# Who opens the gate: bank waits, step tables and one-hots of a counting stage, rearranged

### What does this kernel compute?

```
def _gcn_conv(x, src, dst, W, b, n):
    xw = x @ W
    deg = segment_sum(ones, dst, num_segments=n) + 1.0
    dinv = rsqrt(deg)
    msg = xw[src] * (dinv[src] * dinv[dst])[:, None]
    return segment_sum(msg, dst, num_segments=n) + (dinv * dinv)[:, None] * xw + b

h = relu(_gcn_conv(x, W1, b1)); h = relu(_gcn_conv(h, W2, b2))
x = layernorm(x + _gcn_conv(h, W3, b3))
h_neigh = x @ W_neigh
h_sparse = h_neigh * mask_of_top_k(h_neigh, 32)
neigh = segment_sum(h_sparse[src], dst) / maximum(deg_in, 1)[:, None]
x = layernorm(x + x @ W_self + neigh)
```

### Which lines change?

TensorE itself loads, for every 24 steps, a row of 30 values from one 32-bit table: 24 banks and 6 gates. Every four steps it waits for the count of free banks with the gate's register, kept at 1 or more by an operation on registers. SyncE's part and two semaphores go. The lo one-hots of four steps are made by one tensor-tensor comparison of VectorE, 125 columns by four steps, with the step as the inner index; GpSimd makes none. The weights of a step are then read with a stride of four elements. Tables are 32-bit and are finished once, after the third piece, instead of piece by piece; the table of ends that ScalarE reads is 32-bit too. W1p shares its memory with the lo one-hots. In the last layer the transposes and products of the last chunk come one group of source tiles later, and chunk 2 is summed in banks 4 and 5 ahead of the last source tiles, as chunks 0 and 1 are.

```diff
@@ -51,8 +50,12 @@
 NS = PIECES * PS
 BANKS = 8
 RING = 8
+LOS = 4
+LORING = 4
 GATE = 4
 LOADS = 32
+
+TURNS = 24
 NOWHERE = 32000
 ROUND = 1.5 * 2 ** 23
 BANK = 512
@@ -134,11 +137,12 @@
     S = SX[:, 0:XS0].bitcast(F32)
     X = SX[:, XS0:XS0 + NT * 2 * D]
     Xf = SX[:, XS0:].bitcast(F32).rearrange("p (t d) -> p t d", d=D)
+
+    steps_at = sb("steps_at", [1, NS // TURNS * 32], I32).rearrange("p (r c) -> p r c", c=32)
+    DG = sb("DG", [128, CT * TR], F32)
     W = sb("W", [128, HB, 2 * D], F32)
     W3 = sb("W3", [128, HB, D], F32)
-    W1p = sb("W1p", [128, HB, 2, D], F16)
     sums = sb("sums", [3 * NT, N], F16)
-    DG = sb("DG", [128, CT * TR], F32)
     B12 = sb("B12", [128, 2, D], F32)
     B3 = sb("B3", [128, D], F32)
     ident = sb("ident", [128, 128], F32)
@@ -150,8 +154,10 @@
     deg, dinv, sdeg, rdeg, rneigh = (tabs[0:TR, i, :] for i in range(5))
     rdeg1 = tabs[0:TR, 6, :]
     mhalf = tabs[0:TR, 5, :]
-    bank_at = sb("bank_at", [1, NS], I32)
-    lohot = sb("lohot", [128, RING, 128], F16)
+
+    lohot = sb("lohot", [128, LORING, 128, LOS], F16)
+
+    W1p = lohot.rearrange("p r c s -> p (r c s)")[:, 0:HB * 2 * D].rearrange("p (h a d) -> p h a d", h=HB, a=2)
     stats = sb("stats", [128, CT, 6], F32)
     mv = sb("mv", [128, CT, 2], F32)
     rstd = sb("rstd", [128, CT], F32)
@@ -176,14 +182,18 @@
     o += RING * KEYS
     iota_key = S.bitcast(F16)[:, o:o + KEYS]
     o += KEYS
-    iota_lo = S.bitcast(F16)[:, o:o + 126]
-    o += 126
-    steptab = SX[:, o:o + 4 * NS].bitcast(F32).rearrange("p (q s) -> p q s", q=2)
-    o += 4 * NS
+    iota_lo = S.bitcast(F16)[:, o:o + TR * LOS].rearrange("p (c s) -> p c s", s=LOS)
+    o += TR * LOS
+    steplo = SX[:, o:o + NS]
+    o += NS
+    stepkey = SX[:, o:o + 2 * NS].bitcast(F32)
+    o += 2 * NS
     assert o <= XS0, o
     NGATE = NS // GATE
-    gate_at = DG[0:1, 0:NGATE].bitcast(U16)[:, 0:NGATE]
-    ends_at = DG[0:1, NGATE:NGATE + NW // 2].bitcast(U16)[:, 0:NW // 2]
+    bank_at = steps_at[:, :, 0:TURNS]
+    gate_at = steps_at[:, :, TURNS:TURNS + TURNS // GATE]
+    ends_at = DG[0:1, 0:NW // 2].bitcast(I32)
+    assert NS % TURNS == 0
 
 
     o = 0
@@ -230,8 +240,7 @@
     s_tlo = sem("step_lo_columns_ready")
     s_tab = sem("step_tables_ready")
     s_hots = sem("step_one_hots_ready")
-    s_plo = sem("pool_lo_one_hots_ready")
-    s_go = sem("steps_may_go")
+    s_los = sem("step_lo_one_hots_ready")
     s_cnt = sem("step_counted")
     s_free = sem("window_banks_free")
     s_done = sem("window_pair_evacuated")
@@ -378,17 +387,6 @@
                     sp.dma_start(Xf[a:b, XA + 4 * g:XA + 4 * g + nt, :],
                                  tile_rows(x_t, 4 * g, nt)[a:b]).then_inc(s_xl, 16)
 
-
-            sp.wait_ge(s_tab, PIECES + 1)
-            for j0 in range(0, NGATE, LOADS):
-                n = min(LOADS, NGATE - j0)
-                _, free = nc.values_load_multi_w_load_instructions(
-                    gate_at[0:1, j0:j0 + n], engines=[mybir.EngineType.SP], min_val=1, max_val=NW,
-                    skip_runtime_bounds_check_because="windows are numbered from 0 to NW - 1")
-                for j in range(n):
-                    sp.wait_ge(s_free, free[j])
-                    sp.sem_inc(s_go, 1)
-
             sp.wait_ge(s_cnt, NSTEP)
             for c, a in ((0, wself), (1, wneigh)):
                 sp.dma_start(W4raw[:, :, c * D:(c + 1) * D], a.rearrange("(h p) d -> p h d", p=128)
@@ -504,21 +502,13 @@
             pool.sem_inc(s_pc, 1)
             link(pool.iota(iota_key, pattern=[[1, KEYS]], base=1, channel_multiplier=0,
                            allow_small_or_imprecise_dtypes=True))
-            link(pool.iota(iota_lo, pattern=[[1, 126]], base=0, channel_multiplier=0,
+            link(pool.iota(iota_lo, pattern=[[1, TR], [0, LOS]], base=0, channel_multiplier=0,
                            allow_small_or_imprecise_dtypes=True))
 
-            link(pool.memset(lohot[:, :, TR:128], 0.0))
+            link(pool.memset(lohot[:, :, TR:128, :], 0.0))
             for c, (p0, p1) in enumerate(((0, 32), (32, 64), (64, 128))):
-                link(pool.memset(lohot[p0:p1, :, TR + c:TR + c + 1], 1.0))
+                link(pool.memset(lohot[p0:p1, :, TR + c:TR + c + 1, :], 1.0))
             pool.sem_inc(s_pc, 1)
-
-            for s in range(1, NSTEP, 2):
-                if s % PS == 1:
-                    pool.wait_ge(s_tlo, s // PS + 1)
-                if s >= RING:
-                    pool.wait_ge(s_cnt, s - RING + 1)
-                pool.tensor_scalar(lohot[:, s % RING, 0:TR], iota_lo[:, 0:TR], steptab[:, 1, s:s + 1], None,
-                                   ALU.is_equal).then_inc(s_plo, 1)
 
             for n, (a, b) in enumerate(POWERS):
                 pool.wait_ge(s_degc, 1 if b <= SUMS[3] else 2)
@@ -565,13 +555,14 @@
         def _(act):
             for p in range(PIECES):
                 act.wait_ge(s_places, p + 1)
-                act.activation(steptab[:, 1, p * PS:(p + 1) * PS], P[:, KB[p], PS:2 * PS], ACT.Copy
+                act.activation(steplo[:, p * PS:(p + 1) * PS], P[:, KB[p], PS:2 * PS], ACT.Copy
                                ).then_inc(s_tlo, 1)
 
 
             PAIRS_W = NW // 2
             last_of = [(-(-TR * t // WIN) + 1) // 2 - 1 for t in SUMS[1:]]
-            act.wait_ge(s_tab, PIECES + 1)
+            act.wait_ge(s_tab, 1)
+            count = act.alloc_register("count")
             for j in range(PAIRS_W):
                 if j % LOADS == 0:
                     n = min(LOADS, PAIRS_W - j)
@@ -579,7 +570,8 @@
                         ends_at[0:1, j:j + n], engines=[mybir.EngineType.Activation], min_val=1,
                         max_val=NSTEP, skip_runtime_bounds_check_because="counts of steps, at least one")
                 b = 2 * j % BANKS
-                act.wait_ge(s_cnt, ends[j % LOADS])
+                act.reg_alu(count, act.to_reg(ends[j % LOADS]), 1, ALU.max)
+                act.wait_ge(s_cnt, count)
                 act.activation(ATt[:, :, 2 * WIN * j:2 * WIN * (j + 1)].rearrange("p t (b c) -> p b t c", b=2),
                                P[:, b:b + 2, 0:KEYS].rearrange("p b (t c) -> p b t c", c=WIN), ACT.Copy
                                ).then_inc(s_done, 1)
@@ -738,10 +730,11 @@
 
                 if s >= RING:
                     dve.wait_ge(s_cnt, s - RING + 1)
-                if s % 2 == 0:
-                    dve.tensor_scalar(lohot[:, s % RING, 0:TR], iota_lo[:, 0:TR], steptab[:, 1, s:s + 1], None,
-                                      ALU.is_equal)
-                dve.tensor_scalar(keyhot[:, s % RING, :], iota_key, steptab[:, 0, s:s + 1], None,
+                if s % LOS == 0:
+                    dve.tensor_tensor(lohot[:, s // LOS % LORING, 0:TR, :], iota_lo,
+                                      steplo[:, s:s + LOS].unsqueeze(1).broadcast_to([128, TR, LOS]),
+                                      ALU.is_equal).then_inc(s_los, 1)
+                dve.tensor_scalar(keyhot[:, s % RING, :], iota_key, stepkey[:, s:s + 1], None,
                                   ALU.is_equal).then_inc(s_hots, 1)
 
             dve.wait_ge(s_pc, 2)
@@ -750,22 +743,20 @@
                 dve.tensor_tensor(tmpk[:, piece(p)], P[:, WB[p], 0:PS], iota_s[:, piece(p)], ALU.is_equal)
                 link(dve.scalar_tensor_tensor(nb[0:1, piece(p)], P[0:1, WB[p], PS:2 * PS], float(BANK),
                                               iota512[0:1, piece(p)], ALU.mult, ALU.subtract))
-                dve.tensor_scalar(fl[0:1, piece(p)], nb[0:1, piece(p)], BANK * (BANKS - 1) / 2, TURN, ALU.add, ALU.add)
                 dve.wait_ge(s_tlo, p + 1)
-                link(dve.scalar_tensor_tensor(steptab[:, 0, piece(p)], P[:, KB[p], 0:PS], 1.0, tmpk[:, piece(p)],
+                link(dve.scalar_tensor_tensor(stepkey[:, piece(p)], P[:, KB[p], 0:PS], 1.0, tmpk[:, piece(p)],
                                               ALU.add, ALU.mult))
-                dve.scalar_tensor_tensor(bank_at[0:1, piece(p)], fl[0:1, piece(p)], TURN, nb[0:1, piece(p)],
-                                         ALU.subtract, ALU.subtract).then_inc(s_tab, 1)
                 if p < PIECES - 1:
                     for s in range(p * RING // 2, (p + 1) * RING // 2):
                         hots(s)
             dve.wait_ge(s_places, PIECES + 1)
             dve.scalar_tensor_tensor(ends_at[0:1, :], P[0:1, EB, 1:NW:2], 1.0, iota_s[0:1, 1:NW:2], ALU.add, ALU.add)
-
-            dve.tensor_scalar(gate_at[0:1, 0:NGATE - 1], nb[0:1, GATE - 1:NS - GATE:GATE], -1.0 / BANK, 1.0,
-                              ALU.mult, ALU.add)
-            dve.tensor_scalar(gate_at[0:1, NGATE - 1:NGATE], nb[0:1, NSTEP - 1:NSTEP], -1.0 / BANK, 1.0,
-                              ALU.mult, ALU.add).then_inc(s_tab, 1)
+            link(dve.tensor_scalar(fl[0:1, :], nb[0:1, :], BANK * (BANKS - 1) / 2, TURN, ALU.add, ALU.add))
+            by_turn = [a[0:1, :].rearrange("p (r c) -> p r c", c=TURNS) for a in (fl, nb)]
```

(55 more changed lines are left out.)

### What does the profiler show before the change?

The page is one execution under the profiler, slowest core; times in us unless marked ns, Lnnn a source line. Parts: engine busy times, 40 slices in busy tenths (PEclk is TensorE's granted clock), DMA queues, the critical chain, the costliest instruction groups (busy, mean ns, idle before and its releaser), DMA issues.

```text
span 927.9 us, 16212 instructions
## 1 busy us (share of the span) xinstructions
PE 819.3 (88%) x5180; PEld 542.0 (58%) x5180; DVE 487.2 (53%) x1650; ACT 216.0 (23%) x315; POOL 275.5 (30%) x377
## 2 busy tenths in 40 slices
PE   3577777657669999999999999999999998999997
PEld 1222222222225654555565555798899987999996
DVE  7699999879774222212221122236778666622222
ACT  0025567789781010111000000001111111000000
POOL 2599999879750000000000000021321121110000
PEclk9989888889679999999999999999999999999999
DMA  7100000000000100014010002311222143131110
GB/s 181 26 1 1 1 1 1 10 1 6 4 26 1 28 1 23 22 50 111 1 28 1 23 23 72 89 28 45 63 65 57 36 110 101 41 83 50 51 45 22
DMA packets 38034, 35.49 MB, mean 38 GB/s; under 512 B 3856, under 2 KB 37900, under 8 KB 37975
## 3 DMA queue, kind: packets, MB, share of 16 engines
q1 hardware_dynamic: 37615, 34.25, 14.1%
q10 hardware_dynamic: 360, 0.47, 0.4%
HBM read 19.77 MB, written 14.46 MB: 37 GB/s over the span
## 4 chain that ended last, share of the span: by engine, by line
PE 61%; DVE 18%; ACT 10%; issue 5%; SPq 2%; ACTq 2%; POOL 1%; DVEq 1%; DMA 0%; POOLq 0%
PE P L1077 29%; PE P L1087 21%; DVE SX L744 9%; ACT AT L583 4%; ACT P L588 4%; PE P L1149 4%; DVE lohot L742 3%; PE P L1053 3%; PE P L1199 2%; PE P L1132 2%; SPq L385 1%; DVE SX L987 1%; DVE B L981 1%; ACTq L578 1%; POOL SX L556 1%
## 5 line engine op out<-in xcount | busy, mean ns | idle before, releaser
L1087 PE MATMUL P<-SX,AT 125*125 125x256 f16 x2500 | 280.3, 274 | 0.0
L1087 PEld LDWEIGHTS P<-SX,AT 125*125 (+1 forms) x2500 | 275.7, 137 | 1.5 <-DVE SX L916 0.2
L1077 PE MATMUL P<-AT,SX 125*128 (+2 forms) x1400 | 272.4, 354 | 0.0
L1053 PE MATMUL P<-SX,lohot 128*128 128x500 f16 x548 | 168.4, 438 | 71.6 <-DVE SX L744 41.1
L520 POOL TENSOR_SCALAR lohot<-SX 128x125 f16<-128x125 f16 x274 | 211.6, 788 | 45.9 <-PE P L1053 33.4
L1077 PEld LDWEIGHTS P<-AT,SX 125*128 125x128 f16 x1400 | 128.4, 98 | 136.9 <-issue 3.2
L744 DVE TENSOR_SCALAR SX<-SX 128x500 f16<-128x500 f16 x548 | 184.6, 377 | 0.0
L1053 PEld LDWEIGHTS P<-SX,lohot 128*128 128x128 f16 x548 | 59.6, 109 | 180.1 <-issue 158.5
L540 POOL TENSOR_TENSOR SX<-SX,B 125x1024 f32<-125x1024 f32 (+1 forms) x7 | 14.8, 2117 | 354.5 <-DMA SX<-in_x 354.5
L583 ACT ACTIVATE AT<-P 128x1000 f16<-128x1000 f32 x79 | 78.2, 994 | 90.1 <-PE P L1053 90.0
L848 DVE SCALAR_TENSOR_TENSOR SX<-P,tabs,SX 125x256 f16<-125x256 f32 (+1 forms) x50 | 20.9, 478 | 129.4 <-ACT SX L620 129.4
(11 more groups left out here) (117 smaller groups left out, 390.2 us busy)
## 6 DMA issues: line engine op xcount, KB each, us to landing
SX<-xparts SPq DMA_DIRECT2D x15, 448.0 KB
SX<-in_x SPq DMA_DIRECT2D x12, 448.0 KB
xparts<-SX SPq DMA_DIRECT2D x10, 448.0 KB
base<-SX SPq DMA_DIRECT2D x25, 112.0 KB
SX<-base SPq DMA_DIRECT2D x6, 448.0 KB
out<-SX SPq DMA_DIRECT2D x12, 224.0 KB
xparts<-SX SPq DMA_DIRECT2D x23, 112.0 KB
SX<-xparts SPq DMA_DIRECT2D x15, 52.0 KB
```

The source lines that it names most:

```text
L1053: pe.matmul(Pf[:, bass.ds(bank[s % LOADS], KEYS)], lohot[:, s % RING, :], keyhot[:, s % RING, :], start=False, stop=True, skip_group_check ...
L1077: last = pe.matmul(P[:, 2 * (k % 2) + h, 0:nt * TR], lhs, rhs, start=first and u == 0 and a == 0, stop=final and u == n - 1 and a == 1)
L1087: last = pe.matmul(P[0:TR, 2 * (k % 2) + j // 2, (j % 2) * D:(j % 2 + 1) * D], lhs, rhs, start=first and u == 0 and a == 0 and j % 2 == 0, ...
```

### How fast was the old version?

| what | value |
|---|---|
| median of 3 runs | 930.18 us (929.5 to 934.53) |
| the profiled execution's own time | 929.7 us |
| its span | 927.9 us |
| TensorE matmul busy | 819.3 us (88%) |
| VectorE busy | 487.2 us (53%) |
| ScalarE busy | 216.0 us (23%) |
| GpSimd busy | 275.5 us (30%) |
| step matmuls (L1053), 548 | 168.4 us busy, mean 438 ns |
| key one-hots (L744), 548 | 184.6 us busy |
| lo one-hots, VectorE (L742), 274 | 74.3 us busy |
| lo one-hots, GpSimd (L520), 274 | 211.6 us busy |
| evacuations (L583), 79, and zeroings (L588), 75 | 78.2 and 75.5 us busy |
| aggregations of layers 3 and 4 (L1087), 2500 | 280.3 us busy |

### What was expected?

VectorE was taken to pace the counting stage's first half and ScalarE's evacuations to set the second's end. First half 8, first step 4, SyncE's load 5, ScalarE's floor -4 and tail 4 sum to 17 us: 913 us, range 903 to 924.

### Faster or slower?

Faster: a run takes 2.7% less time than it did.

The kernel after takes 905.08 us (median of 4 runs, 904.38 to 906.4) against 929.84 us (4 runs) for the kernel before in the same comparison: 24.8 us less, ratio 0.9725, 95% interval 0.9691 to 0.9759. The spans of the profiled executions are 904.6 and 927.9 us, 23.3 us apart.

The account below looks back on a forecast made before the run.

Parts of the forecast that it names:

- The main cause: Counting stage's first half: without GpSimd's one-hots VectorE takes 0.35 us a step instead of 0.40, about 13 us over some 290 steps.
- the second half of the counting stage: ScalarE's evacuations set its end; 5 us gained from SyncE's load, about 4 us of the stage taken back.
- the new operation: Counting stage: VectorE's 500-column tensor-tensor per four steps, priced at 0.36 us; with four key one-hots, 1.4 us for four steps.
- the first step: Counting stage's start: TensorE's own load costs about 2 us against 6.44 us waiting for SyncE; table a little later; 4 us gained.
- the first half: Counting stage until ScalarE takes over near 149 us: 13 us from the one-hots less 5 for loads, 8 us gained.
- TensorE's register loads: Counting stage's first half: each idles TensorE about 2 us, now each 24 steps; the ring of eight absorbs most; 5 us off.
- The lower clock: Counting stage: after each of 23 loads TensorE might fall to it and take 0.438 us for every step.
- The feared case: Counting stage at lower clock: 0.52 us a step, 35 us lost over the first 290 steps, near 955 us; slower 0.07.
- The +5: Counting stage's second half: SyncE's 6.45 us at 186.75 stands in the chain of waits; removing it gains 5 us.
- The -4: Counting stage: ScalarE's evacuation floor is met earlier, which takes back about 4 us.
- The last layer: Kernel's tail: later transposes and the chunk pulled forward fill TensorE's 3.38 us idle and the sparse-part wait; net 4 us gained.
- the new wait for a bank: Last layer: a new wait for evacuated banks may cost 1 us.

### Why was the prediction right in direction and short in size?

It forecast 913 us (903 to 924) and faster with a chance of 0.86; measured were 905.08 us, 24.8 us less than before where it had said 17. The main cause is that GpSimd no longer works beside VectorE, which is worth about 12 us; the largest miss is the second half of the counting stage, forecast at 1 us and measured at 7.6.

**The main cause: GpSimd slowed VectorE.** Before, GpSimd made half of the lo one-hots beside VectorE, which set the pace of the counting stage. With GpSimd's one-hots merely left out and VectorE's work unchanged the old kernel fell from 930.75 to 918.36 us, and VectorE began a pair of steps each 0.68 us instead of 0.79. With VectorE's four-step operation in their place, and nothing else changed, it took 918.08 us. With the new kernel and GpSimd given the same amount of useless work it rose from 905.08 to 916.82 us. So about 12 of the 24.8 us are this. The prediction read it from two distances in the trace and set 13 us for it in the stage's first half (up to the 292nd of the 548 steps, near 149 us before), where VectorE sets the pace; with the new one-hots alone that half gained 12.5 us (117.8 to 105.3). The Trainium skill, page "SBUF — State Buffer", section "SBUF: two separate sides", says that GpSimd and certain VectorE operations (those in a 2-port mode, or with two inputs in SBUF) share one pair of SBUF ports, that whichever starts first has it for its whole instruction, and that the other blocks fully. That GpSimd's work slows VectorE the runs confirm. The size is far below a block for all of GpSimd's recorded time: with GpSimd busy for 0.79 us per two steps VectorE lost 0.11 us. How much of the 0.79 us is GpSimd's own waiting, and whether the port pair is the cause, no run here shows.

**Right: the new operation costs VectorE nothing extra.** The one comparison that makes the lo one-hots of four steps was priced at 0.36 us from a similar operation of 552 columns (13.61 us to the next start at 13.97 in the trace before); the next operation starts 0.33 us after it, and four steps take 1.37 us where 1.4 were forecast.

**Right: the first step.** Forecast 4 us for TensorE's own load in place of SyncE's; the first step came 4.55 us earlier.

**Right in size for the first half, on an incomplete account of the loads.** The prediction forecast 8 us there, 13 for the one-hots less 5 for TensorE's register loads, each 24 steps instead of 32, of which it held that the ring of eight one-hots absorbs most. Measured were 6.8 us in the traces, 12.5 with the one-hots alone and minus 5.9 with tables and gates alone. The 5 us were an allowance and not worked out, so that it fits is in part luck. What the ring does not absorb is the length of the stall: in the new kernel a group of 24 steps with the clock at full speed throughout took 8.86 us where VectorE alone takes 8.21, behind a stall of 2.09 us, while behind stalls of 2.03 us and with the slower steps of the old kernel VectorE idled for only 0.06 us when the clock stayed up (the 32 steps from 121.86 us). The lower clock, which the prediction named only as a danger, comes on top in some groups: behind the load at 118 us TensorE worked for some 4 us at about 0.42 us a step, half its speed, and groups of this kind took 9.04 to 9.48 us. A load each 12 steps cut the stall to 1.37 us, kept the granted clock at 1.00, removed both costs (99.8 us for the first half instead of 111.1), and brought the kernel to 892.8 us. The feared case (0.52 us for every step, 955 us) did not come, because the clock rises again within a group: over the stretch from 30 to 150 us the step took 0.379 us. The Trainium skill, page "TensorE: Matmul & The Clock Gate", section "HAM oscillation — how this bites in real kernels", describes a kernel that falls back to the low clock in each of its gaps; the new kernel does so behind seven of its eleven loads between 36 and 137 us (granted clock 0.57 to 0.62 over the 4 us behind each), and not behind the other four.

**Wrong: the second half of the counting stage.** The prediction gave it +5 us for the load of gates into SyncE's registers at 186.75 us, which then stood in the chain of waits, and took 4 us back, because ScalarE's evacuations were the floor and would be met earlier. The traces show 7.6 us (118.1 to 110.5), not 1. The +5 was right: with tables and gates alone changed this half fell to 112.7 us, by 5.4. The -4 was wrong: nothing was taken back, and another 2.2 us were won. They come from VectorE's faster steps, but only once SyncE's loads are gone. With the one-hots alone changed this half stayed at 117.8 us, with a load of SyncE of 6.45 us at 173.53 us in its chain of waits; in the new kernel, given useless work for GpSimd, it took 112.6 us instead of 110.5. So that half was not all ScalarE's: before, SyncE's load was followed by steps at VectorE's pace (198 to 207 us in the chain of waits). By whole times the gates and tables are worth 6.5 us on the old kernel (930.75 to 924.24) and 8.1 us on the one with the new one-hots (918.08 to 909.94, both with the old last layer); this points the same way, but the runs of one kernel spread by more than the difference.

**The last layer, a little short.** Forecast 4 us net, measured 4.9 us when the last layer alone was put back (905.08 to 909.94), and 5.2 in the traces of before and after. TensorE's idle 3.38 us and 0.98 us there are gone, and so is the lower clock behind the first (32 matmuls in 3.66 us instead of 5.32), which the sum had left out; the new wait for a bank is 1.12 us, as foreseen.

The parts, one-hots 12.7, gates 6.5 and last layer 4.9 us, add to 24.1 of the 24.8 us. That they fit so closely is in part chance: the 95% interval of the one-hots' part alone is about 5 us to either side, and the gates and the faster steps gain more together than apart.

### What carries over to other kernels?

An engine that helps the bottleneck engine can slow it: compare the bottleneck's distance from start to start with the helper idle and with the helper running before giving it half of the work. When a stall on TensorE is made by loading registers, its length can matter more than its count: compare it with what the ring of operands can bridge. Here twice as many loads of half the size were faster by 12.3 us. Before a loss is put down to the lower clock, look in the same trace for a stretch with the same stall at full clock. And a stall that is hidden now is part of the bill of any change that makes its surroundings faster.

### What did the runs show of the hardware?

- 30 values read into TensorE's registers idled it for 2.1 to 2.4 us (mostly 2.33), 15 values for 1.37 us; 32 values in the kernel before, without the gate's register operation behind them, for 2.03 us. Of 32 values SyncE's take about 6.5 us, all three times that they stand in the chain of the kernel with the new one-hots alone.
- With a load each 24 steps the granted clock was 0.87 from 30 to 150 us, with a load each 12 steps 1.00, and 353 steps were done in it instead of 317. Stalls of nearly the same length were followed by either level: 2.27 us at 127.65 us by full clock, 2.33 us at 54.15 us by 0.58.
- A weight tile of 128 columns read with a stride of four elements took 121 ns to load in the mean of 548 (the old kernel with the new one-hots, mean granted clock 0.954); read without a stride, 109 ns (the old kernel without GpSimd's one-hots, 0.957). It did not lengthen the kernel: the two took 918.08 and 918.36 us.
- GpSimd's comparison of 128 x 125 beside VectorE lengthens VectorE's key one-hots by some 0.045 us each (four in 1.22 instead of 1.04 us), while the operation behind VectorE's four-step comparison still starts after 0.32 to 0.33 us.
